# A two-layer graph network on eight cores: large elementwise work moved from GpSimd to VectorE, loads re-laid and split over two queues, every engine's order rewritten

**Profiler page.** One profiled execution on the slowest core, in us unless ns is written; L12 is line 12 of the kernel. 1 busy time (PEld: TensorE's weight loads), 2 busy tenths in 40 slices (PEclk: granted clock), 3 DMA queues, 4 the chain that ended last, 5 costly groups with the idle time before them and its releaser, 6 DMA issues.

```text
span 87.9 us, 1692 instructions; the slowest of 8 cores (84.2 to 87.9 us)
## 1 busy us (share of the span) xinstructions
PE 65.5 (75%) x416; PEld 60.6 (69%) x416; DVE 53.8 (61%) x172; ACT 43.0 (49%) x102; POOL 40.1 (46%) x78
## 2 busy tenths in 40 slices
PE   0003296948995907999999999459999999999900
PEld 0002285948894906998998999348989999989700
DVE  2320594268999799758000979994768682473760
ACT  0005132088748945393796859263657402074430
POOL 5119359139896995056994196950500000014000
PEclk9999999999999995559999999999999999999999
DMA  0869999730000000000000000000000000200003
GB/s 6 157 70 79 344 265 294 272 149 18 0 0 4 7 0 0 0 0 4 0 0 7 0 0 0 0 0 0 0 0 7 0 0 0 95 24 11 4 0 119
DMA packets 2602, 4.26 MB, mean 48 GB/s; under 512 B 288, under 2 KB 1568, under 8 KB 2592
## 3 DMA queue, kind: packets, MB, share of 16 engines
q1 hardware_dynamic: 2592, 4.14, 18.0%
HBM read 3.62 MB, written 0.52 MB: 47 GB/s over the span
## 4 chain that ended last, share of the span: by engine, by line
PE 47%; DMA 12%; DVE 11%; issue 11%; SPq 7%; ACT 6%; DVEq 1%; POOL 1%; ACTq 0%; POOLq 0%
DMA hh_raw<-hh 12%; PE bank L550 8%; PE bank L551 7%; PE bank L552 7%; PE bank L680 6%; PE bank L681 6%; PE bank L682 6%; PE bank L557 3%; DVE affL L1231 2%; DVE y L1158 2%; SPq L346 2%; ACT yfar L819 2%; SPq L344 2%; PE bank L701 2%; DVE n L1102 1%
## 5 line engine op out<-in xcount | busy, mean ns | idle before, releaser
L680 PE MATMUL bank<-diffH,w2H 128*128 128x256 f32 x34 | 9.8, 287 | 0.0
L681 PE MATMUL bank<-diffL,w2H 128*128 128x256 f32 x34 | 9.6, 283 | 0.0
L682 PE MATMUL bank<-diffH,w2L 128*128 128x256 f32 x34 | 9.6, 282 | 0.0
L499 POOL TENSOR_TENSOR x<-hT,zT 128x512 f32<-128x512 f32 x2 | 2.6, 1299 | 15.1 <-ACT zT L819 15.1
L473 POOL TENSOR_TENSOR w2L<-w_raw,w2H 128x512 fp32r<-128x512 f32 (+1 forms) x6 | 7.7, 1320 | 0.0
L557 PE MATMUL bank<-ident 128*128 128x128 f32 x42 | 6.5, 313 | 0.0
L681 PEld LDWEIGHTS bank<-diffL,w2H 128*128 128x128 f32 x34 | 6.4, 189 | 0.0
L680 PEld LDWEIGHTS bank<-diffH,w2H 128*128 128x128 f32 x34 | 6.4, 189 | 0.0
L682 PEld LDWEIGHTS bank<-diffH,w2L 128*128 128x128 f32 x34 | 6.4, 189 | 0.0
L557 PEld LDWEIGHTS bank<-ident 128*128 128x128 f32 x42 | 6.3, 232 | 0.0
L1074 DVE TENSOR_SCALAR maskT<-adjT_sb 128x512 fp32r<-128x512 f32 x4 | 1.7, 425 | 7.4 <-DMA adjT_sb<-adjT 7.3
(11 more groups left out here) (170 smaller groups left out, 238.8 us busy)
## 6 DMA issues: line engine op xcount, KB each, us to landing
adjT_sb<-adjT SPq DMA_DIRECT2D x4, 256.0 KB, 9.1
w_raw<-conv SPq DMA_DIRECT2D x1, 576.0 KB, 11.7
w_raw<-conv SPq DMA_DIRECT2D x1, 512.0 KB, 11.1
out<-c SPq DMA_DIRECT2D x4, 128.0 KB, 1.8
ih_raw<-ih SPq DMA_DIRECT2D x1, 384.0 KB, 11.9
x_sb<-x SPq DMA_DIRECT2D x2, 128.0 KB, 2.7
x_sb<-x SPq DMA_DIRECT2D x1, 256.0 KB, 7.7
hh_raw<-hh SPq DMA_DIRECT2D x1, 192.0 KB, 10.5
```

The costliest lines, as they stand in the source:

```text
L680: pe.matmul(result, w2H[:, k, :], mH[:, :, window], start=first, stop=False)
L681: pe.matmul(result, w2H[:, k, :], mL[:, :, window], start=False, stop=False)
L682: end = pe.matmul(result, w2L[:, k, :], mH[:, :, window], start=False, stop=last)
```

**Starting point.**

| what | before |
|---|---|
| time, median of three runs | 88.99 us |
| span of the profiled execution, slowest core | 87.9 us |
| the eight cores' spans | 84.2 to 87.9 us |
| TensorE busy | 65.5 us (75%) in 416 matmuls |
| VectorE busy | 53.8 us (61%) |
| ScalarE busy | 43.0 us (49%) |
| GpSimd busy | 40.1 us (46%) |
| HBM read | 3.62 MB |
| chain that ended last | PE 47%, DMA 12%, DVE 11%, issue 11%, SyncE's issuing 7%, ACT 6% |

**Computes.**

```python
h = relu(layernorm(x))                       # first layer: attention over neighbours
hW = h @ W
s = leaky_relu(hW @ (a1 + a2), 0.2)
att = softmax(where(adj > 0, s[:, :, None], -9e15), axis=2)
x = x + elu(att @ hW)
h = relu(layernorm(x))                       # second layer
c = relu(bn1(conv1(h.T)));  c = bn2(conv2(c))   # 1 tap, then 17 taps along the nodes
x_conv = relu(c + h.T).T
p = h @ w_se.T + b_se                        # 3 columns
A = exp(-|p_n - p_m|^2) * adj
x_nmp = A @ relu(h @ w_msg.T + b_msg)
gi = concat(x_conv, x_nmp) @ w_ih.T + b_ih;  gh = h @ w_hh.T + b_hh
r, z = sigmoid(gi_r + gh_r), sigmoid(gi_z + gh_z)
n = tanh(gi_n + r * gh_n)
x = x + (1 - z) * n + z * h
```

**Patch.** Nearly all large elementwise work of GpSimd goes to VectorE: the low parts of all weights, the sums of neighbouring taps, the differences, half of the masking of affinities, the old state, and the softmax shares. GpSimd keeps the powers for the layernorms, row kinds, shifts and constants. ScalarE issues seven of the loads; every slice of `x`, `adj`, `conv2` and the output becomes its own contiguous tensor. All `spare` matmuls go. `messages` takes one plain float32 product in place of three passes. PSUM banks are assigned anew; the convolution's common parts are taken first in their two products with the high part and then in the one with the low part, and those of the second pair are interleaved with the first pair's gates. The blend of the last pair is regrouped. In ScalarE's list the splits of `mid` and `hh` move behind the first layer's early work.

```diff
+CONV2_CUTS = [(0, 8), (8, TAPS)]
...
-        P_z, P_y = [bank[0], bank[2], bank[4], bank[6]], [bank[1], bank[3], bank[5], bank[7]]
-        P_deg, P_cW = P_y, P_z
...
+        P_z, P_y = [bank[0], bank[1], bank[4], bank[5]], [bank[2], bank[3], bank[3]]
...
         def _(sp):
...
+            load_x(0)
+            load_adj(0)
+            load_x(2)
+            load_adj(2)
+            sp.dma_start(mid_raw[:, :], mid).then_inc(mid_loaded, 16)
+            load_conv2(0)
+            load_conv2(1)
...
         def _(pool):
...
-            mid_weights()
-            shares(0)
-            weigh(1)
-            total(1)
-            conv2_sums(0)
-            shares(1)
-            conv2_sums(1)
...
-            conv2_low(0)
-            conv2_low(1)
-            conv2_low(2)
-            differences(0)
...
         def _(pe):
...
-            spare(P_y[0], 5)
...
-            spare(P_conv2[0], 10)
...
+            def messages(q):
...
+                    last = pe.matmul(P_ms[t][g][:, MS * h:MS * (h + 1)], hT[:, t, 128 * j:128 * (j + 1)], w_ms,
+                                     start=True, stop=True)
...
+            def common_high(t, n0, n1):
...
+                    pe.matmul(result, w2H[:, k, :], mH, start=(n == 0), stop=False)
+                    pe.matmul(result, w2L[:, k, :], mH, start=False, stop=False)
...
+            def common_low(t, n0, n1):
...
+                    last = pe.matmul(result, w2H[:, k, :], mL, start=False, stop=(n + 1 == COMMON))
...
         def _(act):
...
+            def loads():
+
+                t, b = blocks(1)
+                act.dma_start(x_sb[:, t, b], x[1]).then_inc(x_loaded[1], 16)
+                act.dma_start(adjT_sb[:, 0, 1], adjT[1]).then_inc(adj_loaded[1], 16)
+                act.dma_start(att_sb[:, :], att).then_inc(att_loaded, 16)
+                act.dma_start(adjT_sb[:, 1, 1], adjT[3]).then_inc(adj_loaded[3], 16)
+                act.dma_start(b_ms[:, :], ms_bias.partition_broadcast(128)).then_inc(ms_bias_loaded, 16)
+                act.dma_start(hh_raw[:, :, :], hh).then_inc(hh_loaded, 16)
+                act.dma_start(ih_raw[:, :, :], ih).then_inc(ih_loaded, 16)
...
+            loads()
+            front(0)
             attention_weights()
-            front(0)
-            mid_weights()
             row_counts(0)
+            row_counts(1)
             sums_out(0)
-            row_counts(1)
-            hh_weights()
             front(1)
             weights(0)
-            normalise(2)
             weights(1)
...
+            front(2)
             conv2_high(0)
+            w1_weights()
+            hh_weights()
             weights(2)
...
         def _(dve):
...
+            def row_shares(u):
+
+                t, b = blocks(u)
+                dve.wait_ge(pexp_ready, u + 1)
+                v = own.mark(dve.tensor_tensor(weighed[:, t, :, b], pexp[:, t, :, b], counts[:, t, :, b], ALU.mult))
+                dve.wait_ge(own.sem, v)
+                own.mark(dve.tensor_tensor(pexp[:, t, 0, b], pexp[:, t, 0, b], pexp[:, t, 1, b], ALU.subtract))
+                v = own.mark(dve.tensor_tensor(den[:, t, b], weighed[:, t, 0, b], weighed[:, t, 1, b], ALU.add))
+                dve.wait_ge(own.sem, v)
+                v = own.mark(dve.reciprocal(rden[:, t, b], den[:, t, b]))
+                dve.wait_ge(own.sem, v)
...
+            def conv2_low(n):
+                k0, k1 = W2_GROUPS[n]
+                dve.wait_ge(w2_high, n + 1)
+                dve.tensor_tensor(w2L[:, k0:k1, :], w2_raw[:, k0:k1, :], w2H[:, k0:k1, :].bitcast(F32),
+                                  ALU.subtract).then_inc(w2_low, 1)
...
+            row_shares(1)
+            mask(3)
+            conv2_sums(0)
...
+            row_shares(2)
+            hh_weights()
...
+            w1_weights()
+            hidden_low(0)
...
+            conv2_low(0)
...
+            conv2_low(1)
+            odd_low(0)
+            differences(0)
...
+            kept_state(2)
+            kept_state(3)
+            taken_state(3)
+            kept_sum(2)
+            kept_sum(3)
+            last_result(2)
+            last_result(3)
```

More of the change, by code:

```diff
@@ L34 @@
 S3 = 3
-MS = D + S3 + 1
+MS = D + S3
 EPS = 1e-5
@@ L121, in bass_gnn_kernel @@
         rden = sb("rden", [128, PAIRS, BLOCKS])
-        near = sb("near", [128, PAIRS, BLOCKS])
-        far = sb("far", [128, PAIRS, BLOCKS])
+        shares = sb("shares", [128, PAIRS, 2, BLOCKS])
         yfar = sb("yfar", [128, PAIRS, BLOCKS, D])
@@ L240, in bass_gnn_kernel @@
         rstd1_ready = sem("rstd1_ready")
-        n1_ready = sem("n1_ready")
+        shift1_ready = sem("shift1_ready")
+        n1_ready = [sem(f"n1_ready{u}") for u in range(len(UNITS))]
         hT_full = sem("hT_full")
@@ L334, in _, with load_x, load_adj, load_conv2 @@
         def _(sp):
-            for u in UNITS_OF_PAIR[0]:
+            def load_x(u):
                 t, b = blocks(u)
[L338 to L351, removed]
+                sp.dma_start(x_sb[:, t, b], x[u]).then_inc(x_loaded[u], 16)
+            def load_adj(q):
+                sp.dma_start(adjT_sb[:, q // 2, q % 2], adjT[q]).then_inc(adj_loaded[q], 16)
+            def load_conv2(i):
+                k0, k1 = CONV2_CUTS[i]
+                sp.dma_start(w2_raw[:, k0:k1, :], conv2[i]).then_inc(conv2_loaded[i], 16)
+            load_x(0)
[5 more added lines that the diff above has]
+            load_conv2(1)
             for q in range(GRAPHS):
@@ new lines, in part @@
+            def part(t, n):
+                k, source, a = PARTS[n]
+                mH, mL = ((oddH[:, t], oddL[:, t]), (diffH[:, t, :, 0], diffL[:, t, :, 0]),
+                          (diffH[:, t, :, 1], diffL[:, t, :, 1]))[source]
+                result = (P_odd[t][:, 0:N], P_conv2[t][:, 0:N], P_conv2[t][:, N:2 * N])[source]
+                window = slice(a, a + N // 2)
+                return k, result.rearrange("p (b n) -> p b n", b=2), mH[:, :, window], mL[:, :, window]
+            def common_high(t, n0, n1):
+                pe.wait_ge(oddH_ready, t + 1)
+                for n in range(n0, n1):
+                    k, result, mH, mL = part(t, n)
@@ L677, in conv2_parts @@
                     if t == 0:
                         pe.wait_ge(w2_low, group_of(k) + 1)
-                    window = slice(a, a + N // 2)
-                    pe.matmul(result, w2H[:, k, :], mH[:, :, window], start=first, stop=False)
-                    pe.matmul(result, w2H[:, k, :], mL[:, :, window], start=False, stop=False)
-                    end = pe.matmul(result, w2L[:, k, :], mH[:, :, window], start=False, stop=last)
-                    if n + 1 == COMMON:
-                        end.then_inc(odd_full, 1)
@@ L685, in conv2_parts @@
-                    if n + 1 == len(PARTS):
-                        end.then_inc(conv2_full, 1)
+                    pe.matmul(result, w2H[:, k, :], mH, start=(n == 0), stop=False)
+                    pe.matmul(result, w2L[:, k, :], mH, start=False, stop=False)
+            def common_low(t, n0, n1):
+                pe.wait_ge(oddL_ready, t + 1)
+                for n in range(n0, n1):
+                    k, result, mH, mL = part(t, n)
+                    last = pe.matmul(result, w2H[:, k, :], mL, start=False, stop=(n + 1 == COMMON))
+                if n1 == COMMON:
+                    last.then_inc(odd_full, 1)
@@ new lines, in conv2_parts @@
+            def conv2_parts(t, n0, n1):
+                pe.wait_ge(diffL_ready, t + 1)
+                if n0 == COMMON:
+                    pe.wait_ge(*[(hT_ready, 1), (xcp_ready, 2)][t])
+                for n in range(n0, n1):
+                    k, result, mH, mL = part(t, n)
+                    if t == 0:
+                        pe.wait_ge(w2_low, group_of(k) + 1)
+                    last = passes(result, w2H[:, k, :], w2L[:, k, :], mH, mL, n == COMMON, n + 1 == len(PARTS), k % 2 == 1)
+                if n1 == len(PARTS):
+                    last.then_inc(conv2_full, 1)
@@ L733, in conv_gate @@
[L733 to L742 removed]
+                pe.wait_ge(nmpH_ready, t + 1)
@@ new lines, in conv_gate_high, with conv_gate_low @@
+            def conv_gate_high(q, gate):
+                t, c = tokens(q)
+                result = (P_r, P_up, P_ni)[gate][t]
+                pe.wait_ge(xcH_ready, q + 1)
+                pe.matmul(result[:, c], ihH[:, 2 * gate, :], xcH[:, t, c], start=False, stop=False)
+                pe.matmul(result[:, c], ihL[:, 2 * gate, :], xcH[:, t, c], start=False, stop=False)
+            def conv_gate_low(q, gate):
+                t, c = tokens(q)
+                result = (P_r, P_up, P_ni)[gate][t]
+                pe.wait_ge(xcL_ready, q + 1)
+                last = pe.matmul(result[:, c], ihH[:, 2 * gate, :], xcL[:, t, c], start=False, stop=(q % 2 == 1))
+                if q % 2 == 1:
+                    last.then_inc((r_full, up_full, ni_full)[gate], 1)
@@ L745, in _ @@
+            degrees(0)
             attention_weights()
-            degrees(*graphs(0)[0])
```

(255 more changed lines are left out.)

641 lines of the change are left out of this document (262 added, 379 removed).

**Outcome.** The kernel now needs 10.3% less time.

The kernel takes 79.9 us after the change (79.84 to 79.97, four runs) and 89.03 us before in the same comparison (88.73 to 89.2): a ratio of 0.897, 95% interval 0.894 to 0.900, 9.1 us faster. Some executions of the program are slower, at a lower granted clock; the ratios with an interval leave them out, the medians and ranges take them in.

A forecast was written before the change was run, and what follows sets the result against it. Bound up to about 34 us by the first layer's chain through ScalarE and VectorE, then mostly TensorE. 89 - 3 - 2 - 2 - 0.5 + 2.5 = 84, less 1 us for interleaving: 83 us, 78 to 88.5 in 8 of 10 cases.

The forecast's parts named there:

- VectorE no longer stretched: On the chain, VectorE instructions look stretched while GpSimd is busy beside them; with GpSimd nearly idle, 2 us come back.
- Earlier start by the loads and by ScalarE's list: First layer: the hh split moves behind its next step, adjacency is issued earlier on two queues; 3 us less.
- No gain from the granted clock: From 30 to 40 us, clock 0.66 before: a like dip expected as VectorE's chain still leaves TensorE idle; no gain.
- Spare products: They took 2.23 us of the chain; without them about 2 us go.
- VectorE's added load: Work moved from GpSimd: estimated 11 us of VectorE time, much where it has room; 2 us more on the path.
- The last blend: VectorE's added work costs 0.5 us more in the last blend.
- The messages: One plain product for three in the messages gives perhaps 0.5 us.
- the wider interleaving: It should fill some of TensorE's idle time, 1 us less.
- The way to slower: VectorE bounds 20 to 45 us, TensorE stays longer at half clock: about 92 us; slower by over 0.5% had 0.16.

**Why the prediction was right in its direction and range, and where its steps missed.**

The main cause: GpSimd's large two-input work held up VectorE beside it. With that work back on GpSimd the changed kernel took 87.38 us in place of 79.9, and with work of the same widths on GpSimd that nobody reads, 90.71 us: VectorE's unchanged instructions grew from 56.3 to 70.4 us. The second cause is the loads: with the old ones the changed kernel took 83.18 us.

The time forecast was 83 us, within 78 to 88.5; it came out at 79.9. The direction and the two mechanisms behind most of it (earlier loads, VectorE no longer stretched) were right. That the sum came as close as it did is in part luck: gains that no run bears out (2 us for the spare products, 1.5 for messages and interleaving) made up for the stretch, forecast at 2 us, and the clock, forecast at nothing.

- Earlier start by the loads and by ScalarE's list, 3 us: right in size. On the slowest core graph 1's normalising in the second layer started at 27.22 us in place of 30.22. With the old loads alone put back it started at 30.38 and the kernel took 3.3 us more, so it is the loads that carry this term. The late splits in ScalarE's list alone brought the kernel before about 1.6 us, but with the old loads the changed kernel's new lists started that step no earlier than the kernel before.
- VectorE no longer stretched, 2 us: the mechanism was right, the term far too small. It was read off two instructions on the chain, one of them set beside low parts of smaller shapes (1.76 us beside a mean of 527 ns; its own shape takes 690). Moving the work was worth about 7.5 us when undone, since every stretched step can become TensorE's next wait. From graph 1's normalising to the end the cores took 56.8 to 58.2 us before, 51.0 to 51.7 after, and 56.8 to 58.0 with the work back on GpSimd.
- No gain from the granted clock, since TensorE would still idle: this step failed. On the slowest core the half clock from 33 to 40 us stood behind TensorE's 2.25 us wait for one stretched step; that step now takes 0.60 us in place of 2.70 and the clock is 1.00 through that stretch. With three low parts alone moved, the early gap and its half clock were gone as well. The clock is the smaller part of the gain: with the work back on GpSimd the cores at a mean clock of 0.953 took 58.0 us behind graph 1's normalising and those at 0.964 to 0.967 took 56.8 to 57.3, still 5 us and more above the changed kernel's 51.0 to 51.7.
- Spare products, 2 us: this step failed. With these products alone taken out, the kernel before took 90.22 us beside 89.33, no gain: TensorE stood 3.0 us at the wait that they had filled, where it had waited 1.3. They lay on the chain, but what ended there was VectorE's feature steps, held up by GpSimd.
- VectorE's added load, 11 us in all and 2 us on the path: the moved work measures 13.4 us, yet VectorE is busy only 2.5 us longer. About 1 us shows on the path: the normalising of graph 1 starts 2.07 us behind that of graph 0, 1.00 before, as VectorE has moved work between them. VectorE's share of the chain that ended last fell from 11% to 8%.
- The last blend, 0.5 us more: from TensorE's last product (ending 83.4 us before, 72.6 after) to the end of the span, 4.5 us became 5.7, so 1.2.
- The messages (0.5 us) and the wider interleaving (1 us) weren't tested by themselves.
- The way to slower, VectorE as the bound from 20 to 45 us and TensorE at half clock: its first half came true in the run with unread work on GpSimd (90.71 us, VectorE busy 79% of the span), that is with GpSimd busy, and not by the moved work itself. The half clock wasn't needed for it: one core of that run kept the full clock up to 80 us and took as long behind graph 1's normalising (59.3 us) as the others (59.3 to 59.8).

Left open: how much of the 7.5 us is VectorE held up and how much is GpSimd's slower results. In the run with the work back on GpSimd TensorE's longest wait, 3.4 us, was for a low part that GpSimd made; in the run with unread work no such wait exists, and it lost more. VectorE there had its own added work stretched as well (a `w2L` took 1007 ns in place of 685), which may be why; no run parts the two.

**What to carry to other kernels.**

Giving VectorE's kind of work to GpSimd can cost VectorE more than doing it itself: compare the mean of one shape beside the other engine's work and away from it (868 and 343 ns here), and do so for tiny instructions too. Price such a stretch by the waits that it makes on TensorE, with the clock behind them on top, and not by its own length. And take the work away as a whole: three of the pieces moved alone brought 1.4 us, all of them about 7.5, since the next piece that stayed made the next gap.

**What the runs showed of the hardware that was not expected.**

- A tiny VectorE instruction can be held for as long as a large one: a 24-column `feat` pair took 2.33 us beside a 270- and a 768-column subtraction on GpSimd, and 0.27 to 0.29 us in the kernel after. Held instructions and GpSimd's follow one another: two `n` took 2.70 us while three `w2L` ran in 3.98.
- A wait of TensorE's doesn't always bring the half clock: in the kernel after it waited 2.17 us ahead of its product at 22.10 us, and the granted clock of 20 to 30 us is 1.00; behind 2.25 us in the kernel before it fell to 0.52 on the slowest core, and on core 2 of the same execution it was still 1.00 for the first 2 us.
